# Two layers of gated cross attention and mixture of experts: products of zeros on TensorE, another order of maxima, and the maxima added by GpSimd from a ScalarE copy

## What was changed

1. Products of zeros. A tile `warm_sb` of zeros is set first thing by GpSimd, and `keep_clock(dst, times)` multiplies it with itself: 20 products of 512 columns at the start, 24 of 256 columns before `maxima1(0)`, 20 of 256 columns before `gates_turn(0)`. Nobody reads the results.
2. The start. The `lo` part of the first group of `w0` is made by VectorE (`split_w0(part)`, semaphore `w_first`) instead of GpSimd; the transposes of x and their `hi` copy go ahead of the values, and `values0(0, 1)` goes behind the queries.
3. Attention 1. `maxima1(b)` goes ahead of the scores of the next sequence, `scores1(1, 0)` ahead of `maxima1(0)`. ScalarE copies the transposed maxima from PSUM to the new tile `NMT` (ACT `maxima1`), behind the two exponentials of the sequence before, and GpSimd adds `NMT` to the queries (`shift1`), instead of VectorE adding them from PSUM. VectorE takes both maxima of the next sequence first, with `max1(0, 1)` ahead of `normed(2, 1)`. `queries1(1)` moves on all three engines, on ScalarE from between the two exponentials of sequence 0 to ahead of those of sequence 1.
4. Around moe 1. `route_best(1, 0)` goes ahead of `normalise1(7)`, `hidden1(1)` ahead of `output1(1, w)`, `xn_transposes(3, 1)` and `normed(3, 1)` earlier, `route_gates(1, 1)` one step behind `route_best(1, 1)`.

The order of `ring_order` and the waits follow these moves.

On TensorE, at the start: the last six products of the values, the transposes of x (four, L962) and the first queries, as they were.

The diff, cut to its core (declarations of tiles and semaphores are left out):

```diff
@@ -43,7 +43,7 @@
-    uses = [("k", 0, 0), ("k", 0, 1), ("v", 0, 0), ("v", 0, 1), ("t", 0, 0), ("q", 0, 0), ("q", 0, 1)]
+    uses = [("k", 0, 0), ("k", 0, 1), ("t", 0, 0), ("v", 0, 0), ("q", 0, 0), ("q", 0, 1), ("v", 0, 1)]
     for u in range(UNITS):
@@ -56,17 +56,17 @@
     for b in range(B + 1):
-        uses += {1: [("q1", 1)], B: [("l", 1, 0)]}.get(b, [])
         if b < B:
             uses.append(("m", b))
+        uses += {0: [("t", 2, 1)], 1: [("q1", 1)], 5: [("y1", 0, 0), ("y1", 0, 1)], 7: [("t", 3, 0)],
+                 B: [("l", 1, 0)]}.get(b, [])
         if b:
             uses.append(("o", b - 1))
-        uses += {0: [("t", 2, 1)], 5: [("y1", 0, 0), ("y1", 0, 1)], 7: [("t", 3, 0)]}.get(b, [])
-    for n in range(N1):
+    uses += [("y1", 1, 0), ("y1", 1, 1), ("g", 0), ("t", 3, 1)]
+    for n in range(1, N1):
         if pair1(n) < C1 - 1:
             uses.append(("b", n))
-        uses += {0: [("y1", 1, 0), ("y1", 1, 1), ("g", 0)], 2: [("t", 3, 1)], 3: [("l", 1, 1)],
-                 4: [("g", 1)]}.get(n, [])
+        uses += {2: [("l", 1, 1)], 4: [("g", 1)]}.get(n, [])
     return uses
...
@@ -255,7 +260,7 @@
                     "k1": (k1_los, a + 1), "v1": (v1_done, a + 1), "q1": (q1_los, a + 1),
-                    "m": (shifted1, a + 1), "o": (o_done1, a + 1), "g": (gate_lo, a + 1),
+                    "m": (max_out, a + 1), "o": (o_done1, a + 1), "g": (gate_lo, a + 1),
                     "b": (up1, 2 * a + 2)}[kind]
...
@@ -392,11 +397,17 @@
+            def shift1(b):
+                pool.wait_ge(max_out, b + 1)
+                if b % HB == 0:
+                    pool.wait_ge(q_moved[b // HB], 64)
+                g.tensor_tensor(q1s[:, :, batch(b)], q1s[:, :, batch(b)].bitcast(F32),
+                                NMT[:].unsqueeze(1).to_broadcast([P, 4, P]), ALU.add).then_inc(shifted1, 1)
+
+            g.memset(warm_sb[:], 0.0).then_inc(warm_set, 1)
             const(neg_half[:], -0.5)
...
             rstd_of(0, 0)
-            split_w0(0, 0)
-            split_w0(0, 1)
             const(euler[:], math.e)
@@ -423,6 +434,7 @@
             for b in range(B):
+                shift1(b)
                 for hook in hooks.get(b, ()):
@@ -540,6 +552,13 @@
+            def maxima1(b):
+                name = ("m", b)
+                wait_full(act, name)
+                if b:
+                    act.wait_ge(shifted1, b)
+                sc.activation(NMT[:], ring(name)[:, 0:P], ACT.Copy).then_inc(max_out, 1)
+
@@ -566,11 +585,11 @@
             keys0(0, 1)
+            xnT_hi_copy(0, 0)
             values0(0, 0)
-            values0(0, 1)
-            xnT_hi_copy(0, 0)
             queries0(0, 0)
             queries0(0, 1)
+            values0(0, 1)
             split_w0(1, 0)
@@ -604,17 +623,18 @@
                     hook()
-            hooks = {0: [lambda: xnT_hi_copy(2, 1)],
+            hooks = {0: [lambda: xnT_hi_copy(2, 1)], 1: [lambda: queries1(1)],
                      2: [lambda: split_f1(0), lambda: split_f1(1)], 3: [lambda: split_f1(2), lambda: split_f1(3)],
                      4: [pair_rows], 7: [lambda: xnT_hi_copy(3, 0)]}
+            maxima1(0)
             for b in range(B):
...
                 exp1(b, 0)
-                if b == 0:
-                    queries1(1)
                 exp1(b, 1)
-            hooks = {0: [lambda: gates_hi(0)], 2: [lambda: xnT_hi_copy(3, 1)], 4: [lambda: gates_hi(1)]}
+                if b + 1 < B:
+                    maxima1(b + 1)
+            hooks = {1: [lambda: gates_hi(0), lambda: xnT_hi_copy(3, 1)], 5: [lambda: gates_hi(1)]}
             for n in range(N1):
@@ -653,6 +673,12 @@
+
+            def split_w0(part):
+                sl = slice(0, 512) if part == 0 else slice(512, 768)
+                dve.wait_ge(w_hi, part + 1)
+                v.tensor_tensor(w0_lo[:, 0, sl], w0_raw[:, 0, sl], w0_hi[:, 0, sl].bitcast(F32), ALU.subtract
+                                ).then_inc(w_first, 1)
@@ -816,17 +842,11 @@
                 dve.wait_ge(slot_full[slot], k + 1)
+                if b and j == 0:
+                    wait_full(dve, ("m", b - 1))
                 ins = v.tensor_reduce(NM[:].rearrange("p (j r) -> p j r", r=32)[:, 2 * j:2 * j + 2, 24:28],
...
-
-            def shift1(b):
-                name = ("m", b)
-                wait_full(dve, name)
-                if b % HB == 0:
-                    dve.wait_ge(q_moved[b // HB], 64)
-                v.tensor_tensor(q1s[:, :, batch(b)], q1s[:, :, batch(b)].bitcast(F32),
-                                ring(name)[:, 0:P].unsqueeze(1).to_broadcast([P, 4, P]), ALU.add).then_inc(shifted1, 1)
@@ -865,8 +885,10 @@
             statistics(0, 0)
+            split_w0(0)
             split_ctx(0)
             normed(0, 0)
+            split_w0(1)
             xnT_lo_copy(0, 0)
@@ -900,29 +922,31 @@
             max1(0, 0)
+            max1(0, 1)
             normed(2, 1)
-            max1(0, 1)
-            hooks = {5: [lambda: residual(1, 0, 0), lambda: residual(1, 0, 1), lambda: stats_after(3, 0)],
-                     6: [lambda: normed(3, 0)], 7: [lambda: xnT_lo_copy(3, 0)]}
+            early = {1: [lambda: queries1(1)], 7: [lambda: xnT_lo_copy(3, 0)]}
+            mid = {0: [lambda: xnT_lo_copy(2, 1)], 5: [lambda: residual(1, 0, 0), lambda: residual(1, 0, 1)]}
+            late = {5: [lambda: stats_after(3, 0)], 6: [lambda: normed(3, 0)]}
             for b in range(B):
-                shift1(b)
-                if b == 0:
-                    xnT_lo_copy(2, 1)
+                for hook in early.get(b, ()):
+                    hook()
                 if b + 1 < B:
                     max1(b + 1, 0)
-                    if b == 0:
-                        queries1(1)
                     max1(b + 1, 1)
+                for hook in mid.get(b, ()):
+                    hook()
                 if b:
                     normalise1(b - 1)
-                for hook in hooks.get(b, ()):
-                    hook()
+                for hook in late.get(b, ()):
+                    hook()
+            route_best(1, 0)
             normalise1(B - 1)
-            route_best(1, 0)
-            hooks = {0: [lambda: residual(1, 1, 0), lambda: residual(1, 1, 1), lambda: route_gates(1, 0), lambda: gates_lo(0),
-                         lambda: stats_after(3, 1)],
-                     1: [lambda: normed(3, 1)], 2: [lambda: xnT_lo_copy(3, 1)],
-                     3: [lambda: route_best(1, 1), lambda: route_gates(1, 1)], 4: [lambda: gates_lo(1)],
+            residual(1, 1, 0)
+            residual(1, 1, 1)
+            stats_after(3, 1)
+            route_gates(1, 0)
+            hooks = {0: [lambda: normed(3, 1), lambda: gates_lo(0)], 1: [lambda: xnT_lo_copy(3, 1)],
+                     2: [lambda: route_best(1, 1)], 3: [lambda: route_gates(1, 1)], 4: [lambda: gates_lo(1)],
                      5: [lambda: finish(0, 0), lambda: finish(0, 1)]}
@@ -951,6 +975,11 @@
+
+            def keep_clock(dst, times):
+                for _ in range(times):
+                    mm(dst, warm_sb[:, 0:P], warm_sb[:, 0:dst.shape[-1]], start=True, stop=True)
@@ -962,15 +991,17 @@
-            def weights0(s):
-                if s < G:
-                    pe.wait_ge(w_lo, 2 * s + 1)
+            def weights0(s, part):
+                if s == 0:
+                    pe.wait_ge(w_first, part + 1)
+                elif s < G:
+                    pe.wait_ge(w_lo, 2 * s + part - 1)
...
                 bank = take(name)
-                weights0(s)
+                weights0(s, 0)
                 if g == 0:
...
@@ -1147,12 +1177,13 @@
                 bank = take(name)
+                if b == 0:
+                    keep_clock(bank[:, 256:512], 24)
                 pe.wait_ge(maxed1, 2 * (b + 1))
...
             def outputs1(b):
-                name = ("o", b)
-                bank = take(name)
+                bank = take(("o", b))
                 pe.wait_ge(expd1, 2 * (b + 1))
...
@@ -1206,6 +1237,8 @@
                 bank = take(name)
+                if h == 0:
+                    keep_clock(bank[:, 256:512], 20)
                 pe.wait_ge(gated[1], h + 1)
@@ -1220,13 +1253,15 @@
+            pe.wait_ge(warm_set, 1)
+            keep_clock(SP[:, 0, :], 20)
             keys0(0, 0)
             keys0(0, 1)
+            xn_transposes(0, 0)
             values0(0, 0)
-            values0(0, 1)
-            xn_transposes(0, 0)
             queries0(0, 0)
             queries0(0, 1)
+            values0(0, 1)
             hooks = {4: [lambda: xn_transposes(0, 1)], 12: [lambda: xn_transposes(1, 0)], 13: [lambda: logits(0, 0)],
@@ -1269,37 +1304,41 @@
                 expert0(n)
-            hooks = {0: [lambda: xn_transposes(2, 1)], 5: [lambda: output1(0, 0), lambda: output1(0, 1)],
-                     7: [lambda: xn_transposes(3, 0)]}
+            hooks = {0: [lambda: xn_transposes(2, 1)], 1: [lambda: queries1(1)],
```

(33 more changed lines are left out.)

12 lines of the change are left out of this document (8 added, 4 removed).

## The program it belongs to

```python
x = x + tanh(g_xattn[0]) * attention0(layernorm(x), ctx)   # 16 heads of 64, causal and masked
x = x + tanh(g_ffn[0])   * moe0(layernorm(x))              # 8 experts of width 256, best 2 of 12
x = x + tanh(g_xattn[1]) * attention1(layernorm(x), ctx)   # 16 heads of 8, with biases
x = x + tanh(g_ffn[1])   * moe1(layernorm(x))              # 8 routed experts (best 2), 2 shared, width 64
```

## Where the time went without the edit

| | |
|---|---|
| median of 3 runs | 304.38 us (303.11 to 305.13) |
| the profiled execution | 302.32 us, its span 300.2 us |
| TensorE (PE) busy | 256.6 us (85%), mean granted clock 0.932 |
| VectorE (DVE) busy | 190.8 us (64%) |
| ScalarE (ACT) busy | 109.9 us (37%) |
| GpSimd (POOL) busy | 70.5 us (23%) |
| chain that ended last | PE 66%, DVE 17%, issue 9%, POOL 4% |

### One profiled run, no edit

One profiled execution on the slowest core, in us unless ns is written; L12 is line 12 of the kernel. 1 busy time (PEld: TensorE's weight loads), 2 busy tenths in 40 slices (PEclk: granted clock), 3 DMA queues, 4 the chain that ended last, 5 costly groups with the idle time before them and its releaser, 6 DMA issues.

```text
span 300.2 us, 7061 instructions
## 1 busy us (share of the span) xinstructions
PE 256.6 (85%) x2872; PEld 215.3 (72%) x2872; DVE 190.8 (64%) x476; ACT 109.9 (37%) x187; POOL 70.5 (23%) x83
## 2 busy tenths in 40 slices
PE   0769989999999999899999899457987869488794
PEld 0648777788898887699999799336776657466673
DVE  1455898975539889943667744746598652666643
ACT  3355545456234553412344343061542342111210
POOL 2346382655326324200102200300220100111000
PEclk9999999999999999999999999756799577799799
DMA  7409500300000016985950033003400000000101
GB/s 224 126 10 303 174 3 3 125 19 3 2 0 3 2 22 81 115 293 190 161 121 2 0 107 105 1 0 118 96 2 2 2 2 2 0 1 0 37 2 35
DMA packets 13712, 18.72 MB, mean 62 GB/s; under 512 B 2280, under 2 KB 9832, under 8 KB 13552
## 3 DMA queue, kind: packets, MB, share of 16 engines
q1 hardware_dynamic: 13536, 18.01, 23.9%
q10 hardware_dynamic: 144, 0.26, 0.4%
HBM read 13.55 MB, written 4.72 MB: 61 GB/s over the span
## 4 chain that ended last, share of the span: by engine, by line
PE 66%; DVE 17%; issue 9%; POOL 4%; ACT 2%; DMA 1%; POOLq 0%; DVEq 0%
PE OC L1090 8%; PE MB L951 5%; PE SP L1011 5%; PE MB L1050 5%; PE TP L1020 4%; PE OC L1033 4%; PE MB L953 4%; PE MB L952 4%; DVE NM L819 3%; PE MB L1161 3%; PE MB L1165 2%; PE TP L1202 2%; PE OC L1039 2%; DVE S_sb L674 2%; PE SP L951 2%
## 5 line engine op out<-in xcount | busy, mean ns | idle before, releaser
L388 POOL TENSOR_TENSOR S_sb<-S_sb,nmax 128x512 f32<-128x512 f32 x32 | 33.2, 1039 | 39.9 <-DVE nmax L683 39.9
L775 DVE SCALAR_TENSOR_TENSOR x_sb<-OC,gate,x_sb 128x128 f32<-128x128 f32 x64 | 18.0, 344 | 26.7 <-PE OC L1090 26.6
L1090 PEld LDWEIGHTS OC<-f_w,hid 128*128 128x128 f32 x256 | 30.9, 191 | 1.3
L1090 PE MATMUL OC<-f_w,hid 128*128 128x128 f32 x256 | 31.0, 275 | 0.0
L674 DVE TENSOR_TENSOR S_sb<-SP,maskb 128x512 f32<-128x512 f32 x32 | 21.9, 685 | 12.7 <-PE SP L1011 12.6
L683 DVE TENSOR_REDUCE nmax<-S_sb 128x4 f32<-128x512 f32 x32 | 22.0, 686 | 1.1
L1020 PE MATMUL TP<-id_sb,S_sb 128*128 128x128 f32 x128 | 19.5, 275 | 2.9 <-POOL S_sb L388 2.9
L497 ACT ACTIVATE PT<-TP 128x512 f32<-128x512 f32 x32 | 17.6, 597 | 6.6 <-PE TP L1020 6.6
L1020 PEld LDWEIGHTS TP<-id_sb,S_sb 128*128 128x128 f32 x128 | 15.0, 141 | 6.1 <-POOL S_sb L388 4.7
L1011 PE MATMUL SP<-arena_f 64*128 64x128 f32 x256 | 18.6, 285 | 0.8 <-ACT arena_f L473 0.8
L358 POOL TENSOR_SCALAR var_eps<-mv 128x4 f32<-128x4 f32 x8 | 1.9, 239 | 70.0 <-DVE mv L634 70.0
(11 more groups left out here) (175 smaller groups left out, 607.4 us busy)
## 6 DMA issues: line engine op xcount, KB each, us to landing
arena_f<-in_zeros SPq DMA_DIRECT2D x1, 2048.0 KB, 16.7
w_raw<-in_w SPq DMA_DIRECT2D x4, 384.0 KB, 4.0
k_dram<-f_r SPq DMA_DIRECT2D x3, 512.0 KB, 16.5
arena_r<-k_dram SPq DMA_DIRECT2D x4, 384.0 KB
arena_r<-q_dram SPq DMA_DIRECT2D x8, 192.0 KB
ew_raw<-in_f0w SPq DMA_DIRECT2D x1, 1024.0 KB, 6.4
f_w<-in_f0w SPq DMA_DIRECT2D x1, 1024.0 KB, 10.4
row_dram<-f_r SPq DMA_DIRECT2D x2, 512.0 KB, 3.1
```

Of the source, the lines that this page charges most:

```text
L388: g.tensor_tensor(S_sb[:, b], S_sb[:, b], nmax[:, b].unsqueeze(2).to_broadcast([P, H4, P]), ALU.add).then_inc(shifted, 1)
L775: ins = v.scalar_tensor_tensor(x_sb[:, b, :], OC[:, n % 2, batch(t)], gate0[:, b, e:e + 1], x_sb[:, b, :], ALU.mult, ALU.add)
L1090: ins = mm(OC[:, n % 2, batch(t)], hid[:, n % 2, c, batch(t)], f0_w2[:, e, c, :], start=(c == 0), stop=(c == 1))
```

## Expected

Chains between engines, with an idling TensorE granted the low clock, were taken to bound the kernel. Terms -3.1, -4.1 and -10 sum to -17.2 us from 302.3, 285.1; plus 2.1 for the median, 287.2 us, range 280 to 296.

## Timing with the edit

The edit saved 6.4% of the run time.

The changed kernel takes 285.37 us (median of 4 runs), the kernel before, on the same chip, 304.75 us. The ratio is 0.9358, with a 95% interval of 0.9302 to 0.9414: 6.4% faster, and 1.8 us under the predicted 287.2. The profiled execution took 285.43 us, its span is 283.4 us, against 302.32 and 300.2 before.

The account below looks back on a forecast made before the run.

Parts of the forecast that it names:

- Term 1: Start of the kernel: earlier keys, queries and scores bring the first shift forward, -3.1 us.
- Term 2: Attention 1: -1.2 us up to round 3 and -2.85 us in the later rounds, -4.1 us together.
- the transfer binds in round 3: Attention 1, scores of sequence 4: TensorE idles some 4 us for the second-half queries' way through DRAM, 11.7 us.
- the rival said 5: Attention 1: the second-half queries' transfer doesn't bind, round 3 keeps about 5 us more, 282 us; chance 0.15.
- full-clock loop of 4.63 us: Attention 1, rounds 3 to 7: 0.71 us to the exponentials, 2.03 for both, 1.89 for outputs, 4.63 a round.
- The 1.5 us I had set aside: Attention 1, later rounds: 1.5 us added to 16.9 for a stretch of low level, making 18.4 us.
- the walk: Step-by-step timing from earlier durations; in the tail, from the last transposed scores: expert1(1) at 15.2 us, expert1(5) at 27.5.
- the rival priced at 2.9 us: Attention 1: GpSimd's add slowed 2.3 times beside VectorE to 2.9 us, costing 9 us, kernel 296 us; chance 0.04.
- third rival: Attention 1, every round: GpSimd's add becomes the loop; at 4.5 us the kernel takes 307 us; chance 0.06 that all gain goes.
- Term 3: Tail behind the last transposed scores: new order removes waits around gates and experts, -10 us, bounds -7 and -12.
- 1.1 us that I gave back: Tail: 1.1 us taken off the walked gain of 11.1 us, as TensorE's work packs tightly into 28 us.
- The rival of the low level: Whole kernel: the clock falls in as many stretches as before, terms about -2, -2 and -7, 293 us; chance 0.2.

Follow-up runs that it names:

- the kernel without the transfer: Changed kernel with sequences 4 to 7 given the gathered queries of sequences 0 to 3, so round 3 waits for no second gather; ratio 0.9229, median 284.36 us.
- old tail: Changed kernel with the earlier order behind the last transposed scores on all engines, without the 20 zeros before the gates; ratio 0.9621, median 295.02 us.
- Outputs-first: Changed kernel with TensorE making the outputs of round 2 before the scores of sequence 4, in round 3 alone; ratio 0.9365, median 284.07 us.

## Afterwards

### Why the prediction was right, point by point

**Term 1, the start: -3.1 predicted, -3.25 measured** (scores of attention 1 at 184.76 instead of 188.00). The steps hold within 0.3 us: keys 8.2 (8.47), queries 12.0 (12.25), scores 14.9 (14.78), shift 18.2 (18.00). The zeros ended at 8.39, not at 7.5, because 12 of the 20 ran at the low level's 0.43 us and not 10; `ctxT_lo` was done at 8.32, so this cost at most 0.2 us (the keys of the kernel without any zeros start at 8.25). The kernel without start zeros shows that the order made some 2 of the 3.25 us and the zeros 1.3, and that those 1.3 do not show at the end.

**Term 2, attention 1: -4.1 predicted, -2.9 measured** (239.10 - 245.21 = -6.1, less the start's -3.25). The mechanism is confirmed: the transfer binds in round 3, 11.9 us after `q_lo` (11.7 taken), TensorE idles 4.10 us (4 taken), round 3 starts at 215.07 (218.1 - 3.1 = 215.0 predicted), and the kernel without the transfer wins 4 us where the rival said 5. From round 4 to 7 it took 18.06 us, 18.4 predicted. The term that was mis-sized is the step from round 3 to round 4: I let the full-clock loop of 4.63 us follow directly upon the wait, and it took 5.97, since TensorE fell to the low level once more (outputs 1.60 us at 217.81, transposed scores 0.47 at 221.04). The 1.5 us I had set aside for such a stretch stood in rounds 4 to 7. Rounds 1 and 2 were late too: the walk, with the start's gain, puts them at 199.6 and 204.95, and they came at 200.58 and 205.47, as the outputs of round 0 took 3.6 us at the low level (3.2 was my slow bound). That cost nothing only because TensorE then waited for the transfer anyway.

**The loop and the add.** Adds of 1.26 to 1.28 us (1.26 predicted), copies of 0.28 (0.3), one add of 1.40 that overlapped VectorE's normalising by 0.28 us: the contention that the rival priced at 2.9 us is not there. The Trainium skill, "GPSIMD Engine Reference", section "Performance versus the Vector engine", lets such an add be about twice as slow as on VectorE; the rows say 1.27 to 0.69, 1.8 times. That the move to GpSimd gains nothing in a full-speed round is borne out by the kernel in which VectorE adds first in its round. What I did not see is what else the add's place decides: the add's two other holds, the ring bank until it is done and VectorE's queue behind it. With the add at a careless place those cost 7 to 10 us. The step of the third rival, "The add has 0.3 us of room; beyond that each microsecond costs 7 in all", was wrong: doubling the add cost 1 to 3.5 us instead of 6.8. No round of the changed kernel is the 4.63 us loop (they take 4.9, 9.6, 6.0, 6.5, 5.4 and 6.1), so the add's room is that of the slower rounds, and only rounds 0 and 6 lack it.

**Term 3, the tail: -10 predicted, -10.7 measured.** `expert1(1)` stands 14.9 us behind the last transposed scores (15.2 by the walk), `expert1(5)` 27.9 (27.5), a round 3.15 (3.14). Of the 1.1 us that I gave back only 0.4 was used; the clock is 1.00 from 245.4 to 283 us. By the old tail's ratio, the tail's order with its zeros is worth 8.0 us; the remaining 2.7 I can only put down to the low level in the tail of before, which no run parts from the rest; it is also no larger than the error of such a difference.

Sum of what was measured: -3.25 - 2.9 - 10.7 = -16.8 us of span; the prediction had -17.2. The nearness of the total owes something to luck, as term 2 missed by +1.2 and terms 1 and 3 by -0.85.

**The last step of the sum, from the profiled execution to the median, was the largest miss.** The sum gave 285.1 us for a profiled execution, and 285.43 was measured. I then added 2.1 us, as the median before lay that much above its profiled execution. The changed kernel's median of 285.37 lies 0.06 below its own. That is the 1.8 us between 287.2 and 285.37.

**The rival of the low level** did not come true in its size (293 us): the clock of the three stretches rose to 0.79, 0.87 and 1.00. But the level did return behind the wait of round 3, as it said, and in the outputs of round 4.

**What stays open:** what decides which rounds of attention 1 are granted the low level. TensorE's order is the same up to round 3 in the changed kernel and in the one without the transfer, and yet the second is 1.5 us ahead at round 1, at a clock of 0.90 instead of 0.79. Outputs-first lost 2.3 us in one round in this way, and the two later groups of zeros are worth 1.9 to 3.4 us together but nothing for the middle one alone. Nor does a run part what shortened the attention: the earlier transposes of the maxima and the new place of the second half's queries were not tried apart.

### What to carry to other kernels

When an operation moves to another engine, count what it holds as well as how long it takes: the buffer it keeps until it is done, and the queue behind it. The same add on the faster engine cost 1.4 us, within the error, or 10.2, and only its place in the queue differed. A margin worked out for the ideal round ("0.3 us of room") does not hold where other waits already stretch the rounds; and a wait of an engine whose clock falls when it idles costs more than its length, here 5.0 us for 4.1.

### What the runs showed of the hardware

While the start zeros ran at the low level's pace (0.43 us each until 6.39), the clock column says 1.00 for all of 1 to 15 us. The kernel before has the same: five products of 512 columns start 0.42 to 0.43 us apart between 9.77 and 11.47 us, and the column says 1.00 for 9 to 13 us. So at the start of a kernel that column did not show the low level; the spacing of the products did. Products of zeros in bf16 were enough to bring the keys behind them to 0.47 us instead of 0.77. After idle times of equal length TensorE was not always at the same level: at the gates it idled 3.01 us in one kernel and ran the next eight products in 1.91 us, in another 3.00 us and ran them in 1.16.
